# Causal masks of an attention kernel taken off TensorE and given to VectorE and GpSimd

## The chip, the cores and the metric

The kernel runs on one core of a Trainium2 chip. The metric is the device time of one launch in microseconds (us). A core has five engines with a queue of instructions each: TensorE (PE in the profile, with its weight loads on a row of their own, PEld), VectorE (DVE), ScalarE (ACT), GpSimd (POOL) and SyncE (SP), which here only issues DMAs. Each engine takes its queue strictly in the order in which the program was written, and the engines wait for one another through semaphores.

## The reference

The input is 4 sequences of 1024 tokens with 128 channels. A causal attention layer with 16 heads of 8 channels comes first, then a transformer block whose attention is not causal and whose feed-forward part picks one of 8 experts for every token. Cut to what matters here:

```python
x = x + layernorm(attn(layernorm(x)))            # causal, with rotary embedding
x = x + layernorm(ffn_block(layernorm(x)))       # attention without a mask, then 8 experts
# in attn():
attn = einsum('bhqd,bhkd->bhqk', q, k) / sqrt(dk)
causal = triu(full((T, T), -inf), k=1)           # no key after its query
attn = softmax(attn + causal, axis=-1)
scores = einsum('bhqk,bhkd->bhqd', attn, v)
```

## The kernel before

One sequence at a time goes through an "iteration" (function `iteration`, L358). An iteration does three things at once: it attends to one sequence (`a`), prepares queries, keys and values of the next (`prep`), and finishes the one before (`post`). The order of an iteration is written out by `plan` as a list of ticks; every engine walks through that list and picks its own items. There is one prologue that only prepares (`a=None`, `prep=1`, called `spread` in the code), four causal iterations (`a=1`), four that are not causal, and then the experts.

Queries and keys are each split into three bf16 parts, so that bf16 matmuls give scores of fp32 quality. The 16 heads are 4 groups (`g`) of 4 heads. The attention of a group needs two passes over its scores:

- **The maxima, one group ahead.** For every head and every tile of 128 queries (`qt`) PE writes the scores of these queries against all keys that they may see into one of two PSUM slots (`do_max`), and DVE reduces the slot to one negated maximum per query (L753, tensor_reduce into `NM`). These are 32 units for a group. POOL splits the maxima into three bf16 parts (`split`), PE turns them (`turn`) and a DMA puts them as rows 96 to 98 of the query stack, so that the scores of the second pass come out with the maximum already taken off.
- **The exponentials and the values.** A tick is one tile of 128 keys (`kt`) against one half of the queries (512 columns). The score tile stands with the keys on the partitions. PE writes the scores of four heads into three PSUM buffers in turn (`stb`, L631 to L640), ACT takes the exponential into `PT` (L714), and PE multiplies it with the values (`weigh`, L594, matmuls at L607). In PE's queue the weighing of tick n-1 stands inside tick n, behind the scores of the third head: scores 0, a maximum unit, scores 1, scores 2, a second maximum unit, weigh(n-1), a third unit, scores 3, further units.

Where the attention is causal, a group has 12 ticks: 4 in the first half of the queries (all on the diagonal, 512, 384, 256 and 128 columns wide) and 8 in the second (four full ones, then four on the diagonal). I number the ticks of an iteration 0 to 47, 12 for each group. The masks are added on PE: on a diagonal tick every head has an extra matmul of the identity with a 128 x 128 mask (L633, accumulated onto the first 128 columns, which for that reason are a matmul of their own, L632, with the rest in L635), and so has every maximum unit (L540 for the diagonal 128 columns, L542 for the mask, L545 for the rest).

The preparation of the next sequence hangs on the same ticks. For the keys it is: PE's projections at ticks 28 and 29 (`side k`, `side ks`, evacuated by DVE at L804), the sum and the four pieces of the cut into bf16 parts on POOL (`cut k`: L403, then L853, L407, L853, L410) listed at ticks 30 to 34, the write of the parts to memory by SP (`out k`, L511) and the load of the new stack of group 0 (`load 0`, L424 and L427), both listed at tick 35. The maxima for group 0 of the next sequence begin at tick 36, and wait for that load (`stack_in`). POOL has no place in the ticks themselves: its queue holds the side items alone, one after another:

```python
for it in (it for _, items in ticks for it in items):
    if it[0] == "split":
        ...
```

The initial loads are issued by SP at the start (L327 to L330): constants, rotary tables, biases and the first sequence, and then the `late_loads`: the masks and the constant rows of the key and query stacks. Only PE waits for the late ones (`s_late`), ahead of its first maximum unit. The prologue begins with the statistics of the first sequence on DVE (L783).

## Time and profile before

| | |
|---|---|
| time, median of 3 runs | 1999.42 us (1996.1 to 2004.06) |
| span of the profiled execution | 1996.2 us (the page gives no time of its own beside it) |
| PE busy | 1571.0 us, 79% |
| DVE busy | 1216.1 us, 61% |
| ACT busy | 985.7 us, 49% |
| POOL busy | 382.9 us, 19% |

The span is the time from the first to the last instruction of one execution. Busy means that at least one instruction of the engine was under way; it does not say that the engine was the limit. The program falls into stages: the prologue to about 99.5 us, four causal iterations to about 837 us, four iterations without masks to about 1770 us, and the experts. A row of a timeline that carries "x4" or the like merges instructions that follow one another without a gap.

### The profile page before, as it was taken

What the parts mean: (1) busy time and instruction counts of PE and PEld (TensorE: products, weight loads), DVE (VectorE), ACT (ScalarE), POOL (GpSimd) and SP (SyncE); (2) the same over time, 40 slices, a digit from 0 to 9 for tenths busy, and PEclk for the clock granted to TensorE, in tenths of its full rate; (3) what the DMA queues carried; (4) which work ended last, traced back from release to release, by engine and by line L of the source; (5) the groups of instructions that cost most, each with busy time, mean ns of one, the idle gap of its engine ahead of it and who ended that gap; (6) DMA issues with size and microseconds to landing.
All of it is one profiled execution on the core that took longest, in us unless ns stands there. A gap on an engine that the chain in (4) does not pass through costs nothing. (4 is left out here: it accounts for less than half of the span.)

```text
span 1996.2 us, 28066 instructions
## 1 busy us (share of the span) xinstructions
PE 1571.0 (79%) x10220; PEld 686.2 (34%) x10220; DVE 1216.1 (61%) x1973; ACT 985.7 (49%) x2143; POOL 382.9 (19%) x581
## 2 busy tenths in 40 slices
PE   2499777976896698869987699887999889941598
PEld 1144333433443343322222232222322232211598
DVE  3466555644664475857765578666777678512365
ACT  0055443543454355546765366654676566730243
POOL 3002103200320022011100131002210020004466
PEclk8599888978998798979998799988999899975799
DMA  4110120113011201211123100121011200017531
GB/s 132 72 47 28 70 99 33 44 67 97 22 51 73 83 33 67 94 56 62 74 80 125 57 33 28 70 81 40 33 43 70 82 33 12 12 56 241 181 90 52
DMA packets 66722, 135.73 MB, mean 68 GB/s; under 512 B 9786, under 2 KB 44861, under 8 KB 61645
## 3 DMA queue, kind: packets, MB, share of 16 engines
q1 hardware_dynamic: 63264, 125.55, 18.4%
q0 software_dynamic: 3328, 8.41, 1.2%
q8 instruction: 86, 1.41, 0.3%
q14 instruction: 44, 0.36, 0.1%
HBM read 85.95 MB, written 55.61 MB: 71 GB/s over the span
## 5 line engine op out<-in xcount | busy, mean ns | idle before, releaser
L753 DVE TENSOR_REDUCE NM<-slot 128x1 f32<-128x1024 f32 (+7 forms) x1024 | 976.1, 986 | 444.8 <-PE slot L545 333.9
L714 ACT ACTIVATE PT<-stb 128x512 f32<-128x512 f32 (+3 forms) x1792 | 879.5, 554 | 728.4 <-PE stb L638 456.6
L545 PE MATMUL slot<-KALL,QALL 96*128 96x512 bf16 (+3 forms) x1664 | 503.7, 372 | 50.5 <-DMA QALL<-q_scratch 24.1
L607 PE MATMUL OB<-PT,VG 128*32 128x512 f32 (+3 forms) x3584 | 450.8, 576 | 4.9 <-ACT PT L714 4.2
L638 PE MATMUL stb<-QALL,KALL 99*128 99x512 bf16 x1280 | 407.7, 393 | 24.9 <-PEq L289 12.1
L638 PEld LDWEIGHTS stb<-QALL,KALL 99*128 99x128 bf16 x1280 | 109.3, 99 | 347.8 <-ACT PT L714 243.2
L545 PEld LDWEIGHTS slot<-KALL,QALL 96*128 96x128 bf16 x1664 | 151.2, 102 | 205.9 <-DVE NM L753 62.6
L540 PE MATMUL slot<-KALL,QALL 96*128 96x128 bf16 x512 | 120.0, 235 | 108.9 <-DMA QALL<-q_scratch 36.7
L853 POOL TENSOR_SCALAR NMP<-NM 128x16 bf16<-128x16 f32 x64 | 13.2, 206 | 803.7 <-DVE NM L753 729.4
L632 PE MATMUL stb<-QALL,KALL 99*128 99x128 bf16 x512 | 111.6, 230 | 29.3 <-PEq L289 18.9
L540 PEld LDWEIGHTS slot<-KALL,QALL 96*128 96x128 bf16 x512 | 51.8, 101 | 216.3 <-issue 117.1
L607 PEld LDWEIGHTS OB<-PT,VG 128*32 128x32 f32 x3584 | 71.8, 109 | 155.4 <-ACT PT L714 107.2
L542 PE MATMUL slot<-MASKS,idb 128*128 128x128 bf16 x512 | 120.5, 236 | 0.8 <-issue 0.8
L633 PE MATMUL stb<-MASKS,idb 128*128 128x128 bf16 x512 | 111.3, 230 | 0.0
L635 PE MATMUL stb<-QALL,KALL 99*128 99x256 bf16 (+2 forms) x384 | 108.1, 295 | 0.0
L589 PE MATMUL slot<-CONST,AT 128*128 128x128 f32 x128 | 29.4, 423 | 94.9 <-POOL AT L882 77.8
L632 PEld LDWEIGHTS stb<-QALL,KALL 99*128 99x128 bf16 x512 | 51.7, 102 | 88.4 <-ACT PT L714 40.4
L1221 PE MATMUL pH<-XTS,WS 128*128 128x128 f32 x320 | 81.3, 399 | 0.0
L1221 PEld LDWEIGHTS pH<-XTS,WS 128*128 128x128 f32 x320 | 77.7, 327 | 0.2 <-ACT XTS L1187 0.2
L1196 ACT ACTIVATE MID<-pH,WS 128x128 f32<-128x128 f32 x160 | 45.8, 369 | 62.1 <-PE pH L1221 62.1
L761 DVE TENSOR_TENSOR Y<-slot,BIAS 128x1024 f32<-128x1024 f32 x8 | 9.8, 1224 | 103.8 <-PE slot L589 103.8
L589 PEld LDWEIGHTS slot<-CONST,AT 128*128 128x128 f32 x128 | 27.5, 326 | 99.0 <-issue 81.0
(116 smaller groups left out, 1133.1 us busy)
## 6 DMA issues: line engine op xcount, KB each, us to landing
KALL<-k_scratch SPq DMA_DIRECT2D x32, 576.0 KB
QALL<-q_scratch SPq DMA_DIRECT2D x96, 192.0 KB
heads_scratch<-OT SPq DMA_DIRECT2D x32, 512.0 KB, 3.7
sorted_scratch<-in_no_token SPq DMA_DIRECT2D x8, 962.5 KB
XS<-sorted_scratch SPq DMA_DIRECT2D x40, 192.5 KB, 2.4
q_scratch<-parts SPq DMA_DIRECT2D x48, 128.0 KB, 2.1
k_scratch<-parts SPq DMA_DIRECT2D x7, 768.0 KB, 3.6
NUM<-heads_scratch SPq DMA_DIRECT2D x8, 512.0 KB, 4.8
```

Of the source, the lines that this page charges most:

```text
L540: nc.tensor.matmul(slot(it)[:, at:at + P], w, KS[g][0:MROW, j, at:at + P], start=True, stop=False)
L542: last = nc.tensor.matmul(slot(it)[:, at:at + P], idb[:], mask_q, start=False, stop=True)
L545: last = nc.tensor.matmul(slot(it)[:, c:e], w, KS[g][0:MROW, j, c:e], start=True, stop=True)
L589: last = nc.tensor.matmul(o[:, t * P:(t + 1) * P], AT[:, t * P:(t + 1) * P], wgt[f"o{post}"], start=True, stop=True)
L607: last = nc.tensor.matmul(OB[32 * j:32 * j + 32, off:HALF], VG[g][:, kt, j, :], PT[:, n % 2, j, off:HALF], start=(kt == 0), stop=(kt == la ...
L632: nc.tensor.matmul(o[:, off:off + P], w, QS[g][:, half, j, off:off + P], start=True, stop=False)
L633: last = nc.tensor.matmul(o[:, off:off + P], idb[:], mask_k, start=False, stop=True)
L635: last = nc.tensor.matmul(o[:, off + P:HALF], w, QS[g][:, half, j, off + P:HALF], start=True, stop=True)
L638: last = nc.tensor.matmul(o[:, off:HALF], w, QS[g][:, half, j, off:HALF], start=True, stop=True)
L714: nc.scalar.activation(PT[:, n % 2, j, off:HALF], stb[:, m % 3, off:HALF], ACT.Exp, scale=SCALE).then_inc(exp_done, 1)
L753: emptied(nc.vector.tensor_reduce(NM[:, half, at:at + 1], slot(it)[:, 0:keys], AX.X, ALU.max, negate=True), it)
L1221: last = nc.tensor.matmul(pH[:, u % 2, f * P:(f + 1) * P], w_f, XTS[:, u % 2, :], start=True, stop=True)
```

## The change

Nothing changes in the mathematics. The masks leave PE in both passes.

- In the maximum units PE writes plain scores. DVE reads the slot together with a new constant tile `TRI` (zeros, and the mask in its last 128 columns), adds the two and takes the extreme in one tensor_tensor_reduce. The sum itself goes to a scratch tile, `JUNK`; the extreme goes to `NM`.
- `TRI` is filled on DVE at the head of the prologue, behind a wait for the late loads.
- On diagonal ticks PE writes plain scores too, ACT takes their exponentials, and then POOL sets the exponentials of keys after their query to zero with an affine_select over 4 heads x 128 columns, in place. `weigh` waits for it (`masked`).
- POOL now walks the ticks as the other engines do: first the selection of the tick, then the side items of the tick.

```diff
+                    def select(step, n):
+                        g, half, kt, off, diag, last_kt, chunk = step
+                        if diag:
+                            pool.wait_ge(exp_done, HG * (n + 1))
+                            own = PT[:, n % 2, :, off:off + P]
+                            nc.gpsimd.affine_select(own, own, [[0, HG], [1, P]], ALU.is_ge, 0.0, base=0,
+                                                    channel_multiplier=-1).then_inc(masked, 1)
-                    for it in (it for _, items in ticks for it in items):
+                    for n, (step, items) in enumerate(ticks):
+                        if step is not None:
+                            select(step, n)
+                        side_work(items)
...
                     def weigh(step, n):
                         pe.wait_ge(exp_done, HG * (n + 1))
+                        if diag:
+                            pe.wait_ge(masked, sum(x[0][4] for x in ticks[:n + 1]))
...
-                            if diag:
-                                nc.tensor.matmul(o[:, off:off + P], w, QS[g][:, half, j, off:off + P], start=True, stop=False)
-                                last = nc.tensor.matmul(o[:, off:off + P], idb[:], mask_k, start=False, stop=True)
...
+                            nc.tensor.matmul(o[:, off:HALF], w, QS[g][:, half, j, off:HALF],
+                                             start=True, stop=True).then_inc(st_full, 1)
...
+                    if spread:
+                        nc.vector.memset(TRI[:, 0:T - P], 0.0)
+                        dve.wait_ge(s_late, 16 * len(late_loads))
+                        link(nc.vector.tensor_copy(TRI[:, T - P:T], mask_q))
...
-                            emptied(nc.vector.tensor_reduce(NM[:, half, at:at + 1], slot(it)[:, 0:keys], AX.X,
-                                                            ALU.max, negate=True), it)
+                                emptied(nc.vector.tensor_tensor_reduce(
+                                    out=JUNK[:, slot_of(it) % 2, 0:keys], in0=slot(it)[:, 0:keys],
+                                    in1=TRI[:, T - keys:T], scale=-1.0, scalar=-NEG, op0=ALU.add, op1=ALU.min,
+                                    accum_out=NM[:, half, at:at + 1]), it)
```

What the change does to the queues is seen best in the order of the instructions. First POOL's queue in the first causal iteration, from the four instructions of the `split` ahead of the key preparation to the ones behind it; before:

```order
L868 TENSOR_TENSOR NMP<-NMR,NMP 128x16
L403 TENSOR_TENSOR T<-T 128x1024
L853 TENSOR_SCALAR parts<-T 128x1024
L407 TENSOR_TENSOR T<-T,parts 128x1024
L853 TENSOR_SCALAR parts<-T 128x1024
L410 TENSOR_TENSOR parts<-T,parts 128x1024
L853 TENSOR_SCALAR NMP<-NM 128x16
```

and the same place after (the line numbers are those of the changed kernel):

```order
L867 TENSOR_TENSOR NMP<-NMR,NMP 128x16
L391 TENSOR_TENSOR T<-T 128x1024
L842 TENSOR_SCALAR parts<-T 128x1024
L850 AFFINE_SELECT PT<-PT 128x4x128
L395 TENSOR_TENSOR T<-T,parts 128x1024
L850 AFFINE_SELECT PT<-PT 128x4x128
L842 TENSOR_SCALAR parts<-T 128x1024
L850 AFFINE_SELECT PT<-PT 128x4x128
L398 TENSOR_TENSOR parts<-T,parts 128x1024
L850 AFFINE_SELECT PT<-PT 128x4x128
```

The last three pieces of the key cut, which stood in a row, now stand behind the selections of ticks 32, 33 and 34. Next DVE's queue at the start of the program, to the first maximum units of the prologue, after:

```order
L326 CAST idb<-CONST 128x128
L311 UNCONDITIONAL_BRANCH
L708 UNCONDITIONAL_BRANCH
L719 MEMSET TRI 128x896
L721 CAST TRI<-MASKS 128x128
L772 BN_STATS st<-XIN 128x6 x8
L775 BN_AGGR mv<-st 128x2 x8
```

Before, the statistics of XIN stood directly behind the branches. The row of TRI<-MASKS is the one that waits for the late loads, so the statistics now stand behind that wait. A maximum unit on DVE was one row `TENSOR_REDUCE NM<-slot 128x1`; it is two rows after:

```order
L737 ISA JUNK,NM<-slot,TRI 128x128
L737 ISA NM 128x1
L737 ISA JUNK,NM<-slot,TRI 128x256
L737 ISA NM 128x1
L737 ISA JUNK,NM<-slot,TRI 128x384
L737 ISA NM 128x1
```

The second row of each pair writes the one number per query. At last PE's queue in the second half of group 0 of the first causal iteration, from one weighing to the next, before:

```order
L607 MATMUL OB<-PT,VG 32x512 x4
L632 MATMUL stb<-QALL,KALL 128x128
L633 MATMUL stb<-MASKS,idb 128x128
L635 MATMUL stb<-QALL,KALL 128x256
L632 MATMUL stb<-QALL,KALL 128x128
L633 MATMUL stb<-MASKS,idb 128x128
L635 MATMUL stb<-QALL,KALL 128x128
L540 MATMUL slot<-KALL,QALL 128x128
L542 MATMUL slot<-MASKS,idb 128x128
L545 MATMUL slot<-KALL,QALL 128x512
L545 MATMUL slot<-KALL,QALL 128x384
```

and from there on after:

```order
L592 MATMUL OB<-PT,VG 32x512 [waits masked,exp_done]
L592 MATMUL OB<-PT,VG 32x512 x3
L616 MATMUL stb<-QALL,KALL 128x384 [waits exp_done]
L616 MATMUL stb<-QALL,KALL 128x256 [waits exp_done]
L527 MATMUL slot<-KALL,QALL 128x512 [waits slot_free1]
L527 MATMUL slot<-KALL,QALL 128x512
L616 MATMUL stb<-QALL,KALL 128x256 [waits exp_done] x2
L592 MATMUL OB<-PT,VG 32x384 [waits masked,exp_done]
```

Every masked group of three matmuls is one or two now, no unit of work has changed its place among the others, and each weighing of a diagonal tick has one more semaphore to wait for.

## Rows read from the trace of the kernel before

**Rows 1.** Waits of PE, 99 to 837 us: for whom, us in total, times, longest.

```profile
PE slot L540 <- DMA QALL<-q_scratch: 36.7, 3, 12.4
PE slot L589 <- POOL AT L882: 28.1, 3, 10.9
PE stb L632 <- PEq L289: 18.9, 3, 7.8
...
PE slot L545 <- DMA QALL<-q_scratch: 7.5, 1, 7.5
```

**Rows 2.** Timeline, first causal iteration: start us, duration, engine, line, instruction, idle before.

```profile
203.02 2.13 POOL L410 TENSOR_TENSOR parts<-T,parts 128x1024 bf16<-128x1024 f32 x1
...
205.18 0.38 SPq L511 DMA_DIRECT2D k_scratch<-parts  x1
...
212.73 0.55 ACT L714 ACTIVATE PT<-stb 128x256 f32<-128x256 f32 x2 [0.57 <-PE stb L635]
...
213.47 0.64 PE L607 MATMUL OB<-PT,VG 128*32 128x256 f32 x8
...
227.03 0.29 PE L540 MATMUL slot<-KALL,QALL 96*128 96x128 bf16 x1 [12.42 <-DMA QALL<-q_scratch]
```

**Rows 3.** Timeline, the same place in the fourth causal iteration.

```profile
770.90 0.38 SPq L511 DMA_DIRECT2D k_scratch<-parts  x1
...
781.16 1.45 ACT L714 ACTIVATE PT<-stb 128x384 f32<-128x384 f32 x4 [1.26 <-PE stb L635]
...
792.55 1.03 PE L545 MATMUL slot<-KALL,QALL 96*128 96x512 bf16 x2 [7.49 <-DMA QALL<-q_scratch]
```

**Rows 4.** Timeline of the prologue: the last late load's issue, the first statistics.

```profile
5.85 0.98 SPq L330 DMA_DIRECT2D QALL<-in_key_rows  x1
...
13.12 1.64 DVE L783 BATCH_NORM_STATS2 st<-XIN 128x6 f32<-128x128 f32 x8 [3.35 <-DMA XIN<-in_x]
```

**Rows 5.** Windows: PE, PEld, DVE, ACT, POOL busy (instructions), PEclk, DMA share, GB/s.

```profile
24.00:26.00 2.00, 2.00 (x4) 0.85 (x3) 0.00 (x0) 0.00 (x0) 0.00 (x0) 1.00 0.12 33
26.00:28.00 2.00, 2.00 (x6) 0.77 (x5) 1.28 (x1) 0.00 (x0) 0.00 (x0) 1.00 0.00 0
...
70.00:80.00 10.00, 7.66 (x44) 3.64 (x44) 7.36 (x15) 0.00 (x0) 0.85 (x4) 0.50 0.20 82
```

**Rows 6.** Groups by line and shape: busy us, mean ns, idle before and releasers.

```profile
L410 POOL TENSOR_TENSOR parts<-T,parts 128x1024 bf16<-128x1024 f32 x14 | 30.1, 2147 | 1.2
...
L853 POOL TENSOR_SCALAR parts<-T 128x1024 bf16<-128x1024 f32 x28 | 29.3, 1047 | 106.9 <-ACT T L688 105.7
...
L853 POOL TENSOR_SCALAR NMP<-NM 128x16 bf16<-128x16 f32 x64 | 13.2, 206 | 803.7 <-DVE NM L753 729.4 <-issue 37.4 <-PE slot L545 36.3
```

**Rows 7.** Timeline, last exponential of a tick and weighing of that tick, second half.

```profile
207.48 1.82 ACT L714 ACTIVATE PT<-stb 128x512 f32<-128x512 f32 x4 [0.99 <-PE stb L635]
...
208.88 1.06 PE L607 MATMUL OB<-PT,VG 128*32 128x512 f32 x8
```

**Rows 8.** The same in a first half (178.72, 181.28), with a wait for DVE.

```profile
178.72 0.60 ACT L714 ACTIVATE PT<-stb 128x512 f32<-128x512 f32 x1 [0.25 <-PE stb L635]
...
179.84 0.22 PE L540 MATMUL slot<-KALL,QALL 96*128 96x128 bf16 x1 [0.42 <-DVE NM L753]
...
181.28 1.06 PE L607 MATMUL OB<-PT,VG 128*32 128x512 f32 x8
```

**Rows 9.** Timeline, a score matmul and its mask, one behind the other.

```profile
172.35 0.22 PE L632 MATMUL stb<-QALL,KALL 99*128 99x128 bf16 x1
172.40 0.22 PE L633 MATMUL stb<-MASKS,idb 128*128 128x128 bf16 x1
```

**Rows 10.** Groups by line and shape on DVE.

```profile
L753 DVE TENSOR_REDUCE NM<-slot 128x1 f32<-128x1024 f32 x576 | 680.8, 1218 | 219.0 <-PE slot L545 217.5
...
L761 DVE TENSOR_TENSOR Y<-slot,BIAS 128x1024 f32<-128x1024 f32 x8 | 9.8, 1224 | 103.8 <-PE slot L589 103.8
...
L786 DVE BATCH_NORM_AGGREGATE mv<-st 128x2 f32<-128x6 f32 x160 | 12.8, 152 | 0.7
```

More of the change, by code:

```diff
@@ L279, in build_kernel @@
         q_cut = isem("q_cut")
+        masked = isem("masked")
         pool_chain, dve_chain = isem("pool_chain"), isem("dve_chain")
@@ L294, in build_kernel @@
         KALL = sb("KALL", [KROWS, G, HG, T], BF16, att)
+        TRI = sb("TRI", [P, T], F32, att)
+        JUNK = sb("JUNK", [P, 2, T], BF16, att)
         QS, KS = [QALL[:, g] for g in range(G)], [KALL[:, g] for g in range(G)]
@@ L308, in build_kernel @@
         MASKS = sb("MASKS", [P, 2, P], BF16, att)
-        mask_q, mask_k = MASKS[:, 0], MASKS[:, 1]
+        mask_q = MASKS[:, 0]
         NM = sb("NM", [P, 2, 16], F32, att)
@@ L536, in do_max @@
                         w = QS[g][0:MROW, qt // 4, j, qt % 4 * P:(qt % 4 + 1) * P]
-                        at = qt * P if causal else T
-                        if causal:
-                            nc.tensor.matmul(slot(it)[:, at:at + P], w, KS[g][0:MROW, j, at:at + P],
-                                             start=True, stop=False)
-                            last = nc.tensor.matmul(slot(it)[:, at:at + P], idb[:], mask_q, start=False, stop=True)
-                        for c in range(0, min(at, keys), HALF):
-                            e = min(c + HALF, at)
+                        for c in range(0, keys, HALF):
+                            e = min(c + HALF, keys)
                             last = nc.tensor.matmul(slot(it)[:, c:e], w, KS[g][0:MROW, j, c:e], start=True, stop=True)
@@ L596, in weigh @@
                     def weigh(step, n):
-                        g, half, kt, off, _, last_kt, chunk = step
+                        g, half, kt, off, diag, last_kt, chunk = step
                         pe.wait_ge(exp_done, HG * (n + 1))
+                        if diag:
+                            pe.wait_ge(masked, sum(x[0][4] for x in ticks[:n + 1]))
                         if kt == 0 and chunk >= 1:
@@ L630, in _ @@
                             w = KS[g][:, j, kt * P:(kt + 1) * P]
-                            if diag:
-                                nc.tensor.matmul(o[:, off:off + P], w, QS[g][:, half, j, off:off + P], start=True, stop=False)
-                                last = nc.tensor.matmul(o[:, off:off + P], idb[:], mask_k, start=False, stop=True)
-                                if off + P < HALF:
-                                    last = nc.tensor.matmul(o[:, off + P:HALF], w,
-                                                            QS[g][:, half, j, off + P:HALF], start=True, stop=True)
-                            else:
-                                last = nc.tensor.matmul(o[:, off:HALF], w, QS[g][:, half, j, off:HALF],
-                                                        start=True, stop=True)
-                            last.then_inc(st_full, 1)
+                            nc.tensor.matmul(o[:, off:HALF], w, QS[g][:, half, j, off:HALF],
+                                             start=True, stop=True).then_inc(st_full, 1)
                             if j == 0 and mine:
@@ L752, in _ @@
                             at = j * 4 + qt % 4
-                            emptied(nc.vector.tensor_reduce(NM[:, half, at:at + 1], slot(it)[:, 0:keys], AX.X,
-                                                            ALU.max, negate=True), it)
+                            if it[3]:
+                                emptied(nc.vector.tensor_tensor_reduce(
+                                    out=JUNK[:, slot_of(it) % 2, 0:keys], in0=slot(it)[:, 0:keys],
+                                    in1=TRI[:, T - keys:T], scale=-1.0, scalar=-NEG, op0=ALU.add, op1=ALU.min,
+                                    accum_out=NM[:, half, at:at + 1]), it)
+                            else:
+                                emptied(nc.vector.tensor_reduce(NM[:, half, at:at + 1], slot(it)[:, 0:keys], AX.X,
+                                                                ALU.max, negate=True), it)
                         elif it[0] == "rec":
```

119 lines of the change are left out of this document (61 added, 58 removed).

## The prediction, made blind

> **What bounds the kernel now.** I read the windows first, then PE's waits, then the timeline around each of them. Within a stretch of ticks PE works without a gap, and its queue is the limit. But the causal iterations are not PE-bound from end to end. PE's waits there [rows 1] show three serial chains. At tick 36 PE stands 12.4 us (7.5 us in the fourth iteration) for the stack of group 0, which hangs on the key cut on POOL. At the start of an iteration it stands up to 10.9 us for the product `AT`, behind two DMAs that the reciprocal of tick 4 starts. At the end it waits up to 7.8 us at the barrier, for the loads of groups 1 and 2. So a tick that gets shorter or longer counts only if it stands ahead of one of these chains: ticks 0 to 3 (ahead of the reciprocal), 7 to 34 (ahead of the key cut). Ticks 4 to 6 hide behind `AT`, 37 to 47 behind the loads. The reader is to see in [rows 2] that the write of the key parts is issued at 205.18, 0.03 us after POOL's last piece (203.02 + 2.13), and that PE resumes at 227.03, 21.85 us after that issue.
>
> **The key cut.** Today POOL cuts the keys in one go. In the new order its last piece stands behind the selection of tick 34, which waits for the exponentials of tick 34. Those end at about 213.1 (first half of the row at 212.73, [rows 2]). With a selection of 1.0 us, two hand-overs of some 0.1 us, and the piece of 2.13 us, the write goes out at 213.1 + 0.1 + 1.0 + 2.15 = 216.4, not 205.2. That is 11.2 us later. The pieces before it add a little: selection 32 ends at 209.2 (the exponentials of tick 32 end at about 208.1, [rows 7]), the piece to 211.3, selection 33 to 212.4, the short piece (1.05 us) to 213.5, so selection 34 starts 0.3 us late: 11.5 us. PE already waits there, so nothing covers it. The third iteration repeats the first two. In the fourth the cut has one piece less and its last stands behind selection 33: exponentials to about 781.65 [rows 3], plus 1.1, plus 2.15, is 784.9 against 770.90, or 14.0 us. Sum 3 x 11.5 + 14.0 = **48 us**. The bounds are 44 us (selection of 0.6 us, a POOL queue without backlog) and 65 us (selection of 2.4 us).
>
> **The head of the prologue.** DVE's first work, the statistics at 13.12, now stands behind the late loads, the last of which is issued at 5.85 [rows 4]. The trace has no landing time for it, but nothing else is issued before 41 us, and the DMA share falls to 0.12 in the window 24 to 26 us and to 0 after it [rows 5]. So the loads are in at about 24.5 us. The statistics start at 24.5 plus a small cast of 0.3, **11.7 us** later, and the prologue is one chain from there: statistics, norm, projections, cuts, load, maxima. Bounds 10.9 (loads in at 24.0) and 13.2 us (26.0). The fill of 896 zeros stands ahead of the wait and is hidden by it.
>
> **The selections.** There are 8 x 4 x 4 = 128. POOL's nearest rows [rows 6]: one input, 1024 elements, 1047 ns, and 16 elements, 206 ns, so 0.83 ns an element and 0.19 us fixed; two inputs, 1024 elements, 2147 ns. For 512 elements that is 0.6 us at the one-input rate and 1.15 to 1.3 us at the two-input rate. I take 1.0 us, as a selection computes a condition for every element beside the pass through one input; above, I keep the whole 1024-element row, 2.15 to 2.4 us with hand-over, as the far bound. What is hidden: today the weighing starts 0.8 us after the last exponential of its tick in [rows 7] (208.1 to 208.88), and 0.36 us after it in [rows 2] (213.1 to 213.47), because PE has the third scores and a maximum unit in between. Over four such ticks of a second half I find 0.80, 0.77, 0.36 and 0.36, mean 0.57. After, it starts a selection and two hand-overs after the exponential, 1.17 us, and the exponential comes 0.1 us earlier as its mask matmul is gone. Net 1.17 - 0.57 - 0.1 = +0.5 us. In the first halves the maximum units are short and dense, and PE waits for DVE between them [rows 8]: the weighing starts 181.28 - 179.32 = 1.96 us after the exponential, which covers the selection. Of the four first-half ticks I count one as exposed. On the path then are 4 + 4 + 3 ticks of second halves and 3 of first halves in an iteration, 14 x 4 = 56, at 0.5 us: **28 us**. With 0.6 us a selection it is 56 x 0.1 = 6 us; with 2.35 us it is 56 x 1.85 plus some 36 first-half ticks x 0.6, 125 us.
> The Trainium skill (GPSIMD Engine Reference, Performance pitfalls for Q7 kernels) has a compare-and-select body at 2.03 cycles an element unless it is unrolled to 1.03, at 1.2 GHz. With the fixed 0.19 us that is an estimate of 1.06 us, or 0.63 us unrolled; the total would be 2094 by the one and 2068 by the other. The one-input row agrees with 1.03 cycles (0.83 ns) for a plain pass.
>
> **What PE saves.** A mask matmul holds PE's queue for 0.05 to 0.06 us [rows 9], though its own row says 0.22. All 1024 of them are 61 us of issue time. On the exposed diagonal ticks it is in the 0.1 above. In the first halves it is DVE that sets the pace. There remain ticks without a diagonal, with 2.7 maximum units each: 9 a causal iteration on the path and 3 more in the first, some 39 x 2.7 x 0.06 = **-6 us**. If all of it that stands on the path counted, it would be 35 of 48 ticks x 61 = -44 us.
>
> **DVE.** The main instruction costs what the reduction did: with a slot and an SBUF operand 1224 ns, the reduction of 1024 keys 1218 ns [rows 10]. New is the second instruction of each pair, 512 of them. The trace has none such; the nearest is a tiny one of 152 ns that overlaps its neighbour, so 0.05 to 0.15 us, and I take 0.1. In the second halves DVE idles and it costs nothing. In the prologue DVE sets the pace: 32 x 0.1 = 3 us. In 12 first halves some 17 units each, less the 0.06 us by which PE fills a slot sooner: 12 x 17 x 0.04 = 8 us. Sum **+11 us**, bounds 0 and +30.
>
> **The sum.** 48 + 11.7 + 28 - 6 + 11 = 93 us on a span of 1996.2 is 2089; the median of the runs shown is 3.2 us above that span, which makes **2092 us**. Costs in ticks 36 to 47 (some 4 us an iteration) are left out, as the barrier's wait of 6 to 8 us takes them; in the fourth iteration it is DVE's long reductions that cover them. Iterations without masks keep their instructions.
>
> **The rivals.**
> - *Not slower: PE's time comes back everywhere and the chains absorb the rest.* It wants a selection under some 0.45 us, so that the 0.57 us cover it, and a key write whose delay fades. Then 1999.4 - 44 + 11.7 = 1967 us. For it speaks that PE has no gap within ticks; against it that the new queue puts the last piece behind selection 34 whatever its price, and that PE's wait there is already positive. It decides where the key write goes out less than some 3 us late. Chance 4%.
> - *Half of it:* the selections are hidden and PE saves 44 us, but both late chains are paid: 1999.4 - 44 + 60 = 2015, and with half of the saving 2037. Chance 14%.
> - *A slow selection,* at the two-input, 1024-element price: 48 grows to 65, 28 to 125: 1999.4 + 65 + 12 + 125 - 6 + 11 = 2206. Chance 7%.
> - *The clock.* With PE idle inside ticks, the granted clock may fall to 0.5 in the first halves, as in the prologue, where PE is busy 77% and the clock stands at 0.50 [rows 5]. If the PE work of 12 first halves (some 10 us each) takes half as long again, +60: 2152. Against it: those stretches run at 1.0 today with short waits for DVE. Chance 7%.
> - *The forecast,* 2092, with 2060 to 2125 for a selection of 0.6 to 1.4 us. Chance 68%.
>
> **The range.** 2035 to 2150 leaves out the first rival, most of the second, the third and half of the fourth, some 20%. A change under 0.5% (10 us) is about what a measurement of this kernel cannot tell from none. Slower than that 93%, within it 3%, faster 4%.
>
> **What would show each step.** The write of the key parts in the first iteration some 11 to 12 us later against the end of POOL's first piece than now, and PE's wait for the stack at tick 36 near 24 us less what the ticks before grew. The first statistics near 25 us. Selections of about 1 us; weighings of second-half diagonal ticks whose idle time is ended by POOL, around half a microsecond each; none in most first-half ticks. The prediction is wrong if PE's wait at tick 36 has not grown, if the selections cost several microseconds, or if PE's granted clock drops within the first halves.

## The result and the profile after

The changed kernel took 2077.62 us (median of 4 runs, 2068.85 to 2086.9) against 2001.74 us of the kernel before (4 runs): a ratio of 1.0389, with a 95% interval of 1.0359 to 1.0419. By that ratio it is slower by 78 us (76 between the two medians). The forecast was 2092 us, the range 2035 to 2150. The profiled execution is the shortest of the four, 2068.85 us, with a span of 2066.9 us against 1996.2, so the trace shows 71 us of the loss.

The first line of the page of the changed kernel, and its groups by line (groups: busy us, mean ns of one, idle before it and for whom):

```profile
PE 1539.4 (74%) x8428; PEld 576.8 (28%) x8428; DVE 1221.6 (59%) x2487; ACT 981.5 (47%) x2143; POOL 471.6 (23%) x709
...
L592 PE MATMUL OB<-PT,VG 128*32 128x512 f32 (+3 forms) x3584 | 457.8, 584 | 34.9 <-POOL PT L850 20.4
...
L850 POOL TENSOR_SCALAR_AFFINE_SELECT PT<-PT 128x512 f32<-128x512 f32 x128 | 81.4, 636 | 467.4 <-ACT PT L691 467.3
...
L737 DVE CUSTOM_DVE_ANT_0 JUNK<-slot,TRI 128x1024 bf16<-128x1024 f32 x64 | 78.1, 1221 | 19.2 <-PE slot L527 18.9
...
L737 DVE DVE_READ_ACCUMULATOR2_ANT NM<- 128x1 f32 x512 | 42.6, 83 | 0.0
```

PE does less and the program takes longer. A selection took 0.636 us, where the prediction had taken 1.0. DVE's new main instruction costs what the reduction did (1221 ns against 1218, [rows 10]), and the second of each pair 83 ns, with no idle time ahead of it.

Where the time went is read from five places. The first is the head of the prologue; DVE's timeline (start us, duration, engine, line, instruction, idle before and releaser):

```profile
25.73 0.23 DVE L721 CAST TRI<-MASKS 128x128 f32<-128x128 bf16 x1 [14.22 <-DMA QALL<-in_key_rows]
26.00 1.64 DVE L772 BATCH_NORM_STATS2 st<-XIN 128x6 f32<-128x128 f32 x8
```

The statistics start at 26.00, not at 13.12 [rows 4], and the first iteration starts 12.35 us later than before (111.84 against 99.49, the issue of its load of XIN). The row names the load that DVE waited for.

The second is the key cut of the first causal iteration, in the timeline of POOL, PE and SP's queue:

```profile
225.69 1.04 POOL L842 TENSOR_SCALAR parts<-T 128x1024 bf16<-128x1024 f32 x1
...
227.48 0.63 POOL L850 TENSOR_SCALAR_AFFINE_SELECT PT<-PT 128x512 f32<-128x512 f32 x1 [0.75 <-ACT PT L691]
228.09 2.12 POOL L398 TENSOR_TENSOR parts<-T,parts 128x1024 bf16<-128x1024 f32 x1
228.26 0.64 PE L592 MATMUL OB<-PT,VG 128*32 128x256 f32 x8 [0.63 <-POOL PT L850]
...
230.24 0.38 SPq L499 DMA_DIRECT2D k_scratch<-parts  x1
...
251.70 0.29 PE L527 MATMUL slot<-KALL,QALL 96*128 96x128 bf16 x1 [22.42 <-DMA QALL<-q_scratch]
```

The short piece is done at 226.73 and the last piece can't start before 228.09, as the selection in between waits for ACT. PE then stands 22.42 us for the stack, where it stood 12.42 [rows 2]. Against the mark ahead of it (the write of the heads at 199.81, 186.26 before), the write of the keys is 11.5 us later than it was. In iterations two to four the same difference is 10.3, 10.3 and 12.6 us; together 44.6.

The third is PE's waits in the causal part (90 to 914 us; for whom, us in total, times, longest), and the fourth a stretch of the fourth iteration:

```profile
PE slot L527 <- DMA QALL<-q_scratch: 87.7, 4, 22.8
...
PE OB L592 <- POOL PT L850: 20.4, 38, 1.2
...
PE OB L592 <- ACT PT L691: 10.7, 19, 1.0
...
PE slot L527 <- POOL PT L850: 8.0, 3, 2.7
```

```profile
757.48 1.32 ACT L691 ACTIVATE PT<-stb 128x384 f32<-128x384 f32 x4 [1.19 <-PE stb L616]
...
757.98 2.35 POOL L897 TENSOR_TENSOR RES<-RES,Y 128x1024 f32<-128x1024 f32 x1 [2.02 <-DVE Y L780]
...
760.28 0.64 POOL L850 TENSOR_SCALAR_AFFINE_SELECT PT<-PT 128x512 f32<-128x512 f32 x1
...
760.97 1.04 PE L527 MATMUL slot<-KALL,QALL 96*128 96x512 bf16 x2 [2.66 <-POOL PT L850]
```

The wait for the stack was 36.7 + 7.5 = 44.2 us [rows 1] and is now 87.7. New are 38 waits of 0.54 us for a selection, and three of 2.7 us. In those the selection stands behind the addition to the residual in POOL's queue: the exponentials of its tick end at 758.80, the addition holds POOL until 760.28.

The fifth is the granted clock, in the first iteration, where the first half of group 2 begins. The timeline of PE in the changed kernel, and then windows over the same stretch (PE, PEld, DVE, ACT, POOL busy, PEclk, DMA share, GB/s):

```profile
188.61 0.64 PE L592 MATMUL OB<-PT,VG 128*32 128x256 f32 x8 [0.56 <-POOL PT L850]
...
191.29 0.43 PE L592 MATMUL OB<-PT,VG 128*32 128x128 f32 x8 [1.01 <-ACT PT L691]
...
192.73 0.22 PE L527 MATMUL slot<-KALL,QALL 96*128 96x128 bf16 x1 [0.32 <-DVE NM L737]
...
193.35 0.27 PE L527 MATMUL slot<-KALL,QALL 96*128 96x256 bf16 x1 [0.40 <-DVE NM L737]
...
195.01 1.94 PE L592 MATMUL OB<-PT,VG 128*32 128x512 f32 x8
```

```profile
189.80:193.80 4.00, 2.28 (x18) 0.85 (x17) 2.27 (x11) 2.51 (x5) 2.79 (x7) 0.99 0.00 0
193.80:195.80 2.00, 2.00 (x8) 0.51 (x12) 0.85 (x4) 1.51 (x4) 0.00 (x0) 0.50 0.00 0
195.80:197.80 2.00, 1.80 (x11) 0.23 (x3) 0.39 (x1) 0.22 (x1) 0.00 (x0) 0.67 0.22 72
```

PE was busy 2.28 of 4 us, with a string of short waits, and then the granted clock fell to 0.50 of 2.4 GHz, that is to the lower level of 1.2 GHz. The eight value matmuls at 195.01 took 1.94 us; eight of the same shape took 1.06 us at the full clock [rows 7]. Before, this place ran at the full clock:

```profile
177.50:181.50 4.00, 3.40 (x43) 2.13 (x44) 2.41 (x6) 3.10 (x8) 0.42 (x2) 1.00 0.00 0
181.50:185.50 4.00, 3.28 (x40) 1.94 (x36) 2.69 (x6) 1.63 (x6) 0.00 (x0) 1.00 0.31 106
```

These rows show what such a loss looks like, not when it falls: two kernels below (e2, e3) have the same four waits at this place and keep the full clock through it.

To compare kernels I use one number, and call it the **half-clock work**: over windows of 2 us from the start of the first to the end of the fourth causal iteration, PE's busy time by (1 - PEclk) / 0.5, summed. It is PE's busy time at the lower clock, and the clock costs at most half of it. It was 78.9 us before (most of it the restarts after the long waits) and is 135.0 us after, so up to 28 us of the profiled loss are the clock. The number belongs to one execution, and executions of one kernel differ. The mean granted clock was 0.868 in the profiled execution of the changed kernel and 0.855 to 0.859 in its three others. So I read nothing into differences of some 25 us of half-clock work, unless the mean granted clock of all executions bears them out.

### The profile page after: what moved, and what is told of

The parts are those of the page before. It is cut to its first block and busy times, and to the rows that moved or that the text cites. A ratio compares the mean times of both kernels' runs of the same rounds, so it can differ in the third digit from the quotient of the medians.

```text
span 2066.9 us, 25266 instructions
## 1 busy us (share of the span) xinstructions
PE 1539.4 (74%) x8428; PEld 576.8 (28%) x8428; DVE 1221.6 (59%) x2487; ACT 981.5 (47%) x2143; POOL 471.6 (23%) x709
## 5 line engine op out<-in xcount | busy, mean ns | idle before, releaser
L742 DVE TENSOR_REDUCE NM<-slot 128x1 f32<-128x1024 f32 x512 | 602.9, 1219 | 207.9 <-PE slot L527 206.4
L527 PE MATMUL slot<-KALL,QALL 96*128 96x512 bf16 (+3 forms) x1792 | 549.1, 380 | 214.2 <-DMA QALL<-q_scratch 102.8
L616 PE MATMUL stb<-QALL,KALL 99*128 99x512 bf16 (+3 forms) x1792 | 550.1, 378 | 45.8 <-PEq L275 24.2
L737 DVE CUSTOM_DVE_ANT_0 JUNK<-slot,TRI 128x128 bf16<-128x128 f32 (+7 forms) x512 | 371.2, 755 | 277.5 <-PE slot L527 275.0
L527 PEld LDWEIGHTS slot<-KALL,QALL 96*128 96x128 bf16 x1792 | 160.1, 101 | 528.0 <-issue 190.7
L850 POOL TENSOR_SCALAR_AFFINE_SELECT PT<-PT 128x512 f32<-128x512 f32 x128 | 81.4, 636 | 467.4 <-ACT PT L691 467.3
L881 POOL TENSOR_TENSOR AT<-NUM,REC 128x1024 f32<-128x1024 f32 x7 | 16.4, 2338 | 201.7 <-DMA REC<-rec_scratch 201.7
L1123 DVE COPY WS<-W 128x1156 f32 x40 | 29.8, 744 | 49.5 <-issue 49.5
L1214 PE MATMUL pX<-CONST,XS 128*128 128x128 f32 x40 | 11.5, 287 | 57.3 <-DMA XS<-sorted_scratch 57.3
L842 POOL TENSOR_SCALAR parts<-T 128x1024 bf16<-128x1024 f32 x28 | 29.2, 1044 | 102.1 <-ACT T L665 101.6
L552 PE MATMUL slot<-XT,CONST 128*128 128x512 f32 x96 | 49.1, 641 | 2.2 <-ACT XT L674 1.1
```

Source lines behind the costliest of these rows:

```text
L527: last = nc.tensor.matmul(slot(it)[:, c:e], w, KS[g][0:MROW, j, c:e], start=True, stop=True)
L552: last = nc.tensor.matmul(o[:, c:c + HALF], wgt[f"{name}{prep}"], XT[:, c:c + HALF], start=True, stop=True)
L616: nc.tensor.matmul(o[:, off:HALF], w, QS[g][:, half, j, off:HALF], start=True, stop=True).then_inc(st_full, 1)
L737: emptied(nc.vector.tensor_tensor_reduce(out=JUNK[:, slot_of(it) % 2, 0:keys], in0=slot(it)[:, 0:keys], in1=TRI[:, T - keys:T], scale=-1.0 ...
L742: emptied(nc.vector.tensor_reduce(NM[:, half, at:at + 1], slot(it)[:, 0:keys], AX.X, ALU.max, negate=True), it)
L842: return nc.gpsimd.tensor_scalar(dst, src, 1.0, 0.0, ALU.mult, ALU.add)
```

## The experiments

The experiments were timed in groups, each beside executions of the kernel before, whose median went from 1993.5 to 2004.6 us from group to group. So kernels are compared by their ratios to it; one per cent is 20 us.

**e1_tri: the prologue alone.** The fill of `TRI` and its wait for the late loads move from the head of the prologue to DVE's first maximum unit.

```diff
                         if it[0] == "max":
+                            if not tri_filled[0]:
+                                dve.wait_ge(s_late, 16 * len(late_loads))
+                                link(nc.vector.tensor_copy(TRI[:, T - P:T], mask_q))
```

> The changed kernel, with one edit: DVE's wait for the late loads and the copy into TRI stand ahead of the first maximum unit of the prologue, not ahead of the first statistics. Theory (the wait at the head shifts the whole prologue): statistics back at 13 us, first key write of the prologue back near 45.5 us, total 12 to 13 us below the changed kernel, near 2065 us where it measured 2078. Rival (the prologue has another wait that takes its place, such as the loads of the stacks that PE waits for near 67 us): 0 to 4 us less, 2074 to 2078.

Measured: 2064.72 us, ratio 1.0304 (1.0259 to 1.0349), 17 us under the changed kernel where 12 to 13 were expected; the intervals leave that open. PE's wait for the stack stayed (88.3 us).

**e2_cuts: the key cut alone.** The pieces of the cut stand together again, ahead of the selection of tick 32.

```diff
-            for name, key in (("q", (1, 4 + n + n // 2 + late)), ("k", (2, 6 + n))):
+            for name, key in (("q", (1, 4 + n + n // 2 + late)), ("k", (2, min(6 + n, 7)))):
```

> The changed kernel, with the last pieces of the key cut listed at tick 31 instead of ticks 32 to 34, so that on POOL they stand ahead of the selections of ticks 32 to 34; no other engine's order moves. Theory (the late key write is the largest term): the key write of the first causal iteration goes out 3 x 2.1 + 1 after the first piece, near 219.6 us instead of 230.2, PE's wait at tick 36 keeps its old length of 12 us, and the total falls by 10 to 11 us an iteration and 12 in the fourth, 42 to 45 us, to about 2034. Rival (the selections in front of the weighings are the cost and the key write only moves with them): less than 10 us, above 2068.

Measured: 2034.76 us, ratio 1.0134 (1.0101 to 1.0166), 51 us under the changed kernel, somewhat more than the 42 to 45 expected. The first key write is at 220.19 us, and PE's wait for the stack fell from 87.7 to 43.6 us in all.

**e3_both: the two repairs together.**

> Both edits, the copy into TRI late and the key cut ahead of the selections. If the two terms are independent and add up: 2078 - 13 - 43 = 2022 us. What is then left above the kernel before, some 20 us, is the price of selections and DVE work net of what PE saves. If the two chains were one cost seen twice, it would be near 2035.

Measured: 2016.42 us, ratio 1.0074 (1.005 to 1.0098). The repairs give back 63 us, near the 51 + 17 of the two alone. What is left, 15 us, is the price of the masks themselves. PE's waits from 90 to 900 us:

```profile
PE slot L527 <- DMA QALL<-q_scratch: 43.5, 4, 12.1
...
PE OB L592 <- POOL PT L853: 18.0, 33, 1.2
...
PE slot L527 <- POOL PT L853: 7.2, 3, 2.7
```

**e6_waits: the queue without the selections.** The kernel before, its masks on PE, but POOL walks the ticks and waits on diagonal ones for the exponentials, with no selection behind the wait.

```diff
+                    for n, (step, items) in enumerate(ticks):
+                        if step is not None and step[4]:
+                            pool.wait_ge(exp_done, HG * (n + 1))
+                        side_work(items)
```

> The kernel before, masks on PE as before, with one thing added: POOL walks the ticks and, on each diagonal tick, waits for its exponentials as the selection does, but selects nothing. No PE instruction waits for POOL more than before. Theory (it is the order on POOL's queue, not the selection's work, that delays the key write): the last key piece runs behind the exponentials of tick 34, the write goes out near 215.3 instead of 205.2 us, 10 us later in three iterations and 13 in the fourth: 2001.7 + 43 = 2045 us. Rival (selections are the cost): within 5 us of the kernel before.

Measured: 2043.85 us, ratio 1.0195 (1.0175 to 1.0214). Half of the whole loss comes with a wait that computes nothing. The key write went out at 215.78 us instead of 205.18, and PE's wait for the stack became 86.1 us. PE's half-clock work stayed at 85.9.

**e4_maxonly and e5_selonly: each half alone.** Both keep the two repairs where they apply. The first leaves the masks of the exponentials on PE, the second those of the maxima.

```diff
 # e4: in the ticks
+                            if diag:
+                                nc.tensor.matmul(o[:, off:off + P], w, QS[g][:, half, j, off:off + P], start=True, stop=False)
+                                last = nc.tensor.matmul(o[:, off:off + P], idb[:], mask_k, start=False, stop=True)
...
-                            select(step, n)
 # e5: in the maximum units
+                            last = nc.tensor.matmul(slot(it)[:, at:at + P], idb[:], mask_q, start=False, stop=True)
```

> Both repairs of the queues (copy into TRI late, key cut early), and of the change itself only its VectorE half: the masks of the maxima are added by DVE, the masks of the exponentials are back on PE and there is no selection. The kernel with both repairs and both halves measured 2016, the one before 2004.6. Theory (what is left of the loss is the selection standing between exponential and weighing): 1998 to 2006, no slower than before. Rival (the second DVE instruction of each maximum unit is the cost, as DVE sets the pace in the first halves): still near 2014, and the selection half alone near 2005.

> The key cut early, and of the change only its GpSimd half: selections between exponentials and weighings, the masks of the maxima on PE and reduced as before (so no TRI and no late loads to wait for). Theory (the selection is the remaining loss): 2014 to 2020, as with both halves or worse, since PE keeps the mask matmuls of the maxima. Rival (the DVE half is the loss): 2000 to 2006.

Measured: e4 1992.13 us, ratio 0.9941 (0.9926 to 0.9956); e5 2017.57 us, ratio 1.0088 (1.0068 to 1.0108). The DVE half gains 12 us, more than was expected of it (1998 to 2006), and this version beats the kernel before. The GpSimd half costs 18 us, as expected. Their sum is 6 us and both together cost 15, but that the halves make each other dearer is not shown. The three intervals are wide against those 9 us, and in the traces the effects add up: the causal part is 6.3 us shorter than before in e4, 23.7 longer in e5 and 19.3 longer in e3, and the half-clock work is 21, 44 and 63 us higher.

**e7_double: every selection done twice,** on top of e3.

```diff
+                            link(nc.gpsimd.affine_select(own, own, [[0, HG], [1, P]], ALU.is_ge, 0.0, base=0,
+                                                         channel_multiplier=-1))
                             nc.gpsimd.affine_select(own, own, [[0, HG], [1, P]], ALU.is_ge, 0.0, base=0,
```

> The kernel with both repairs and both halves, each selection done twice one behind the other (0.636 us and a hand-over more before each weighing of a diagonal tick, 128 ticks). It measures how many of the 128 ticks are exposed. Theory of the prediction (56 exposed, the others covered by maximum units, the wait for AT, or the barrier): 56 x 0.66 = +37 us, 2053. Every tick ahead of a chain exposed (92): +61, 2077. All exposed: +84, 2100. A good part of the second selection pays into ticks where the first was hidden, so somewhat more than 37 would still fit: up to +50.

Measured: 2073.6 us, ratio 1.0355 (1.0337 to 1.0373), 57 us over e3, above the expected 37 to 50. PE's waits in the causal part (98.30 to 912.15 us), and windows at the place where the changed kernel lost its clock:

```profile
PE OB L592 <- POOL PT L855: 74.1, 74, 1.9
PE slot L527 <- DMA QALL<-q_scratch: 32.5, 4, 9.4
PE slot L571 <- POOL AT L886: 32.1, 3, 11.9
```

```profile
182.00:186.00 4.00, 2.73 (x26) 0.92 (x18) 1.35 (x4) 1.31 (x6) 2.57 (x3) 1.00 0.00 0
186.00:188.00 2.00, 0.52 (x3) 0.17 (x2) 0.73 (x4) 1.47 (x3) 1.93 (x3) 1.00 0.00 0
...
190.00:198.00 8.00, 7.17 (x28) 1.89 (x32) 3.99 (x19) 3.25 (x9) 2.38 (x4) 0.50 0.29 98
198.00:206.00 8.00, 7.22 (x29) 2.53 (x22) 1.79 (x8) 1.97 (x7) 3.35 (x8) 0.50 0.17 69
```

PE now waits for a selection 74 times, and 49 us longer in all than in e3 (74.1 against 25.2). The clock fell too: the half-clock work rose by 75 us to 217.0, and PE's busy time in the causal part rose by 33 us (612.1 against 578.9), though its work is the same. Other waits swallowed a part: the one for the stack shrank by 11 us, those for exponentials by 6, those at the barrier by 5 and those for `AT` by 3 (35.5 to 32.1). That makes 49 + 33 - 25 = 57 us, which is what the causal part grew by (813.9 against 756.8). So the run does not count 56 exposed ticks: the second selection is felt in more of them, and it costs clock besides.

**e8_split: three heads of a selection early,** the fourth behind its exponential, so that less stands behind the last exponential.

```diff
+                            for j0, j1 in ((0, 3), (3, 4)):
+                                pool.wait_ge(exp_done, HG * n + j1)
+                                own = PT[:, n % 2, j0:j1, off:off + P]
```

> The kernel with both repairs and both halves, the selection cut in two: heads 0 to 2 as soon as their exponentials are done, head 3 alone after the last. From a tiny row of 0.2 us and 0.636 us for 512 elements I estimate 0.5 us for three heads and 0.3 us for one, so that behind the last exponential some 0.3 to 0.6 us of selection remain instead of 0.636. Theory (the part of the selection behind the last exponential is the remaining loss): 8 to 18 us less, 1998 to 2008. Rival (PE waits elsewhere, and POOL's added 0.2 us of work a tick comes back as delay of the other POOL items): 2014 to 2022.

Measured: 2011.52 us, ratio 1.0042 (1.0025 to 1.0059), about 6 us under e3, less than the 8 to 18 expected. The waits for a selection fell from 25.2 to 11.9 us; the half-clock work stayed (140.9 against 141.7). A selection of 384 elements took 522 ns, one of 128 elements 293 ns.

**e9_nomask and e10_plainmax: the price of what stayed on PE and DVE.** Both start from e4.

```diff
 # e9, exponentials without a mask
-                            if diag:
+                            if False:
 # e10, maxima by the reduction of before, over unmasked scores
-                            if it[3]:
+                            if False:
```

> The kernel with only the DVE half of the change (992.1 us above? its median was 1992.1 us), and with the masks of the exponentials left out altogether: no mask matmul on PE, no selection on POOL, plain score matmuls (this leaves out the causal mask of the exponentials). Theory: the 512 mask matmuls of the second pass stand on diagonal ticks, of which some 35 of 48 an iteration lie ahead of a chain, so they cost PE a part of their 31 us of issue time: 5 to 15 us less than 1992, that is 1977 to 1987. The gross price of the selections is then 2016.4 (both chains repaired, selections in place) less this, 30 to 40 us. Rival: in diagonal ticks DVE or ACT sets the pace and the masks of PE are hidden: 1990 to 1993, and the selections cost 24 us gross.

> The same DVE-only kernel (median 1992.1 us) with its maxima taken by the plain tensor_reduce of before over unmasked scores: one DVE instruction a unit, not two (this leaves out the causal mask of the maxima; the masks of the exponentials are on PE as before). Theory: the second instruction of each pair overlaps its neighbours and costs nearly nothing, 1988 to 1993 us; all of the gain of the DVE half comes from the mask matmuls that PE no longer does. Rival: in the prologue and in the first halves, where DVE sets the pace, each of the second instructions costs its 83 ns: 236 units there, some 10 to 20 us less, 1972 to 1982.

Measured: e9 1985.66 us, ratio 0.9912 (0.9898 to 0.9926); e10 1989.07 us, ratio 0.9934 (0.992 to 0.9948). e9 leaves the causal mask of the exponentials out and e10 that of the maxima. So the masks of the exponentials cost 6 us on PE, and the same masks on POOL cost 32 us (1.0074 - 0.9912). The 6 us are net of the clock: with 512 matmuls fewer on PE and no selection anywhere, the half-clock work rose from 99.8 (e4) to 132.1 us, and the mean granted clock was 0.867 to 0.872 in all five executions of e9, against 0.876 to 0.884 in the six of e4. So work taken off PE lowered its clock here without any wait for POOL. The second DVE instruction costs nothing that can be told (e10 against e4), and the unmasked maxima would serve as well as the masked ones: a maximum over more keys is still an upper bound of the row. They save no time, since the masks already cost DVE nothing.

**e11_fill and e12_later: is it PE's gaps?** Both on top of e3. The first has two matmuls with weights of zero in front of PE's wait for a selection, the second moves the weighing of a diagonal tick behind the third maximum unit.

```diff
 # e11, in weigh
+                            if kt:
+                                for i in range(2):
+                                    nc.tensor.matmul(OB[0:32, :], ZB[0:KROWS, :], QS[g][:, half, i, :],
+                                                     start=False, stop=False, skip_group_check=True)
 # e12, in the ticks
-                                if before is not None:
+                                if before is not None and not before[4]:
                                     weigh(before, n - 1)
                                 if mine[2:]:
                                     item(mine[2])
+                                if before is not None and before[4]:
+                                    weigh(before, n - 1)
```

> The kernel with both chains repaired (median 2016.4 us) and with two filler matmuls of 512 bf16 columns, with weights of zero, added onto the output buffer ahead of PE's wait for the selection, on 7 of the 8 diagonal ticks of a group. Seen so far: from 25 us after an iteration's start to its key write, PE works at the half clock for 19.8 us over the four causal iterations before, 47 us in the changed kernel, 56 us with both chains repaired, 122 us with doubled selections. Theory: the granted clock falls because PE idles for the selections; with the fillers in the gaps these 56 us return to 20 to 30, and that gives back some 15 us; the fillers cost PE what of their 0.43 us a tick is not idle time, 5 to 10 us. 2003 to 2012 us. Rival: the clock follows other things, the half-clock time stays at 45 or more, and the fillers only add their own time: 2020 to 2035.

> The kernel with both chains repaired (median 2016.4 us), and PE's weighing of a diagonal tick moved behind the third maximum unit of the next tick, so that the selection has real work of PE in front of it. Theory: PE's 33 waits for the selection (18 us) mostly go, with them a part of the stretches at the half clock (56 us), and the time falls by 8 to 20 us: 1996 to 2008. That the 56 ticks that the forecast called exposed cost what they do for want of 0.5 us of cover would then be shown. Rival: the later weighing holds back the exponentials of the tick after next and the maximum units are pulled together, the gain is lost: 2013 to 2022.

Measured: e11 1999.51 us beside 1993.53 of the kernel before, ratio 1.0036 (1.002 to 1.0052); e12 2022.48 us, ratio 1.0154 (1.0132 to 1.0177). Work added to PE made the program no slower, and by the ratios 8 us faster, though the two intervals (e3 from 1.005, e11 up to 1.0052) just touch. The clock is clearer: the half-clock work fell from 141.7 to 110.6, and the mean granted clock was 0.879 to 0.883 in all 12 executions of e11, against 0.861 to 0.870 in the five of e3 (the kernel before had medians of 0.885 and 0.882 beside them). A single place cannot show this. At 180 us PE is busier in e11 than in e3, but both are at the full clock there. First e3, then e11:

```profile
178.00:182.00 4.00, 2.28 (x18) 0.84 (x17) 2.29 (x12) 2.49 (x6) 2.56 (x7) 1.00 0.00 0
182.00:186.00 4.00, 3.10 (x20) 0.91 (x18) 2.42 (x12) 2.10 (x6) 0.64 (x1) 1.00 0.20 68
```

```profile
176.00:180.00 4.00, 3.52 (x30) 1.10 (x28) 1.97 (x6) 2.65 (x8) 3.60 (x5) 1.00 0.00 0
180.00:184.00 4.00, 3.29 (x25) 1.02 (x20) 2.39 (x10) 2.53 (x6) 1.18 (x4) 1.00 0.00 0
```

PE's waits for a selection fell to 2.3 us, as the fillers stand in their place. The fillers add work and fill the waits at once, so e11 does not say which of the two holds the clock up; e9 (less work, no selection) and e8 (the waits halved, the clock unchanged) speak for the work.

e12 was slower than either theory had it, 16 us over e3. Its waits for a selection hardly changed (24.9 us, 31 times), and the traces show why: 16 of them, as many as in e3, are at the weighing of the third diagonal tick of a second half. In the tick behind it PE's queue holds at most one maximum unit, so there was no third one to put in front. Of the 17 other waits of that kind in e3 12 remain. Its half-clock work rose to 180.6 (39 us more, up to 19 us of time), and why the later weighings cost clock is open.

All kernels side by side. Half-clock work is from the windows, the waits for a selection from PE's waits in the causal part:

| kernel | ratio to before | half-clock work, us | waits for a selection, us |
|---|---|---|---|
| before | 1 | 78.9 | none |
| after | 1.0389 | 135.0 | 28.4 |
| e1, prologue repaired | 1.0304 | 160.4 | 27.6 |
| e2, cut repaired | 1.0134 | 160.2 | 23.0 |
| e3, both repaired | 1.0074 | 141.7 | 25.2 |
| e4, DVE half | 0.9941 | 99.8 | none |
| e5, GpSimd half | 1.0088 | 122.5 | 18.9 |
| e6, waits only | 1.0195 | 85.9 | none |
| e7, selections doubled | 1.0355 | 217.0 | 74.1 |
| e8, selections split | 1.0042 | 140.9 | 11.9 |
| e9, no masks for the exponentials | 0.9912 | 132.1 | none |
| e10, plain maxima | 0.9934 | 101.2 | none |
| e11, fillers | 1.0036 | 110.6 | 2.3 |
| e12, weighing later | 1.0154 | 180.6 | 24.9 |

## Why the prediction was right, and where its steps missed

The sign and the size came out: 2077.6 us measured, 14 us under the forecast and inside its own range of 2060 to 2125. Its steps fared unequally, and the total is this near in part by luck: errors of opposite sign met in it.

- **The key cut, +48 us: right, in mechanism and size.** 11.5 us in the first iteration, as worked out, and 44.6 in all; the lower bound of 44 had assumed just the short selection that was found. e2 gets 51 us back by undoing it. e6 shows that the order of the queue is enough, without any selection.
- **The head of the prologue, +11.7 us: right.** 12.9 us at the statistics, 12.35 at the end of the prologue, within the bounds; e1 gets 17 us back, and its interval includes 12. The estimate from windows placed the landing at 24.5; the trace has it at 25.7.
- **The selections, +28 us: the term is near what was found (28.4 us of waits), but the working under it missed three times, and the errors cancelled.** The duration was mis-sized: 0.636 us, not 1.0. The forecast's own line for 0.6 us gave 6 us. The cover was over-estimated: PE stood 0.54 us on average in 38 waits, where 0.636 + 0.2 - 0.57 - 0.1 would leave 0.17. A part of that cover was mask matmuls of PE itself, which the change removes. In e9, without masks on PE and without selections, the weighings of ticks 32, 33 and 34 start 0.59, 0.27 and 0.21 us after the last exponential of their tick, against 0.81, 0.37 and 0.35 before. And the mean of four ticks hid the thin ones: 16 of the 38 waits are at ticks like 34, while second halves had 26 waits and not the 44 that were counted (first halves 12, as counted). At last, the selection was put behind its exponentials alone, not behind POOL's other work: the addition to the residual in the second to the fourth iteration holds it, for 8.0 us. Net of the PE work that it saves, the GpSimd half costs 18 us (e5).
- **The clock, a rival with 7%: it came in part, and with it a sign of being wrong.** The prediction called itself wrong if PE's granted clock dropped within the first halves, and it did. I count from the last weighing of the group ahead to the fourth of the group itself. There PE did no work at the lower clock in groups 1 and 2 before, and 21 us of it in the changed kernel; in group 3, where PE comes out of the wait for the stack, it was 15 us and is 39. In all it is 56 us more, up to 28 us of time, and not the 60 us that the rival had put on it. The argument against it, that those stretches ran at the full clock before with short waits for DVE, left out that the change removes PE work: e9 loses clock by that alone.
- **What PE saves, -6 us: too small, and gone again.** The DVE half alone gains 12 us, and taking out the masks of the exponentials another 6 (e9). But the bulk of the 61 us of issue time does not come back. In e3 the causal part is 19 us longer than before (756.8 against 737.5). The waits for selections add 25 us, those for exponentials 11.5 (13.5 against 2.0) and those for `AT` 7 (35.5 against 28.1), the barrier takes 6 less, and PE's busy time falls by only 19 us (598.2 to 578.9), not by the 56 of 1024 masks at 0.055. The clock, up to 31 us, accounts for most of the difference. That PE has no gap within ticks was too strong as well: before the change it stood 31 us in 65 waits for DVE.
- **DVE, +11 us: wrong, it is nothing.** The second instruction of a pair starts before the first has ended, and the next pair is not held up. The timeline of the changed kernel:

```profile
82.14 0.69 DVE L737 CUSTOM_DVE_ANT_0 JUNK<-slot,TRI 128x512 bf16<-128x512 f32 x1
82.75 0.08 DVE L737 DVE_READ_ACCUMULATOR2_ANT NM<- 128x1 f32 x1
82.75 0.29 DVE L737 CUSTOM_DVE_ANT_0 JUNK<-slot,TRI 128x128 bf16<-128x128 f32 x1
```

- **The rule on compare-and-select.** The selections of 128, 384 and 512 elements took 293, 522 and 636 ns, so 0.89 ns an element and 0.18 us fixed. Of the two rates in the Trainium skill (GPSIMD Engine Reference, Performance pitfalls for Q7 kernels), 2.03 and 1.03 cycles an element, this is near the unrolled one, for which the prediction had 0.63 us and a total of 2068. The 1.0 us that I chose lay by the slower rate, for a reason that the traces don't bear out. (By the prediction's own terms its total for that rate, 2094, should be about 2096.)

## What to carry to other kernels

Before work is moved to an engine with time to spare, look at what that engine's queue already holds and who waits for it: here a new wait in an idle engine's queue cost more than the work. When a change takes matmuls out of PE's queue, subtract them also from the cover that hides other waits, and ask whether the emptier queue lets the granted clock fall; time saved on PE may come back as slower matmuls. Judge the clock by all executions, not by one place in one trace. Of a change with two halves, time each half: one was worth 0.6%, and was hidden under the other.

## What the runs showed of the hardware

- A selection of 4 x 128 fp32 elements on GpSimd took 636 ns, about what a pass through one input of that size costs there.
- A tensor_tensor_reduce with an accumulator is two instructions on VectorE; the reading one of 83 ns overlaps its neighbours at both ends, and 512 of them cost nothing that could be told (e10 against e4, 0.9934 and 0.9941).
- The granted clock fell to the lower level in a stretch where no wait was over 1.1 us: after PE had been busy 2.28 of 4 us, the same eight matmuls took 1.94 us instead of 1.06. With the same waits, and PE again busy 2.28 of 4 us, it did not fall in e3, so what decides at a single place stays open.
- Less work on PE lowered the mean granted clock (0.867 to 0.872 in e9 against 0.876 to 0.884 in e4), and two filler matmuls before the weighing of 7 of 8 diagonal ticks raised it (0.879 to 0.883 in e11 against 0.861 to 0.870 in e3) without making the program slower.
